# One core, a masked attention readout and a spline lookup: last key products behind the next step's first turn, one rank product, and the slice pick ahead of the softmax bias

## The chip, the cores and the metric

The kernel runs on one core of a Trainium2 chip. The time is the device time of one launch in microseconds (us). Five engines work side by side, each with its own list of instructions, and they meet only at semaphores: TensorE (PE in the rows, its weight loads PEld), VectorE (DVE), ScalarE (ACT), GpSimd (POOL) and SyncE (SP), which here only starts transfers.

## The reference, cut to what matters

```python
def xattn(h, m, mask):                      # h: layernorm(x), m: ctx
    s = einsum('bsd,bmd->bsm', h, m) / sqrt(D)
    a = softmax(where(mask, s, -1e30))
    return where(any(mask), a @ m, 0)
def ffn(x, ...):                            # 64 tiles of 16 channels
    xn = layernorm(x) * gamma + beta
    best_cluster = argmax(sign(xn) @ cluster_sigs.T)
    tile = argmax over that cluster's 8 tiles of (sign(xn) @ tile_sigs.T)
    x_slice = the tile's 16 channels of xn  # its min and max over all tokens
    delta = (b + s * x_local) * output_scale[tile]   # a spline in 16 cells
    return x + (zeros with delta in the tile's channels)
x = x + tanh(g_xattn) * xattn(layernorm(x), ctx, mask)
x = x + tanh(g_ffn) * ffn(layernorm(x), ...)
```

x is 16 x 512 x 1024 in float32. Each token's tile is the argmax of an integer score in which, besides the two products of signs, a small rank breaks ties in favour of the lower index.

## The kernel before, in words

A batch is 512 tokens, held as 128 partitions by R = 4 rows of 1024 channels. The 16 batches run through a pipeline of steps numbered -1 to 18. In the step with number s, the batch s - lag is worked on: lag -1 loads and centres the context and turns the first two channel groups of x; lag 0 turns x (groups x0 to x7 of 128 channels, on PE, copied out of PSUM by ACT into XT), multiplies it with the turned context (`score`) and takes statistics of x on DVE (`x_stats`); lag 1 is softmax, readout and its addition to x on DVE (`add_readout`); lag 2 is the second layernorm (`x1_statistics` and `first_rows` on POOL, `third_row` on ACT, `last_row` on DVE), its turning on PE (`turn_h`), the signs (ACT, into SG) and the key products (`key`); lag 3 picks the tile from the keys (`pick` on DVE), gathers its 16 channels by six levels of predicated copies (`gather`) and keeps running extremes.

The order on each engine is written out by hand in its function `step`. PE's turns share three PSUM banks in the fixed order `ORDER`; `turn_x(st, 2)` takes the bank that h6 held, so it waits only for ACT's reading of h6. `key(st, c)` waits until ACT has read the turned channel group c. Before the key products of group 0, two products of one row each (L1010, `KC` and `KONE`) put the rank into the bank of the keys. KC is made in `constants()` in step 0 from two integer patterns of GpSimd.

The places that the prediction steps through, by their lines: on DVE the largest score (MX, L1304), the softmax bias (NBIAS, L1307), which needs GpSimd's 1/sigma of x (RX, L674), the largest key (KINT, L1354), the one-hot of the tile (OH, L1355), the key's bits (KBITS, L1359), the twelve predicated copies of `gather` (L1375). On POOL, in the order of a step: the x1 statistics from MEAN (L587) to the two small WV (L593, L594), the power RR (L596), MR (L599), YA (L600), NMR (L601), then the normalised rows XH (L618), COEF (L609), the centred context CC (L629), Y and Y0S, the first output X (L667, four rows), the context split CTXH and CTXL (L577, L579), and WL and RX (L673, L674). On PE the turns of x (L960), scores (L981), turns of h (L994), key products (L1012) and readout products (L1049 to L1051). ACT's exponentials (L834) wait for NBIAS.

The path for inputs with keys outside the last 128 (`general`, behind a flag) does not run here.

## Time and profile before

| | us |
|---|---|
| median of 3 runs | 555.97 |
| lowest and highest | 555.46, 559.62 |
| the profiled execution | 556.99 |
| its span, first to last instruction | 554.7 |

| engine | busy us | share of the span |
|---|---|---|
| PE | 447.7 | 81% |
| PEld | 368.0 | 66% |
| DVE | 468.2 | 84% |
| ACT | 367.0 | 66% |
| POOL | 404.6 | 73% |

No engine is busy all the time, and the program has stages: the loads at the start, the steps from about 50 to 426 us, and an end in which the splines are evaluated on DVE and written out. Within the steps the granted TensorE clock is 1.00, behind about 405 us it changes between 1.00 and 0.50. The rows shown further below give the start, the duration and the idle time before an instruction; an engine that shows no idle time over a whole step sets that step's length.

### The profile page before, as it was taken

The numbers are of one execution on the slowest core, as the hardware profiler recorded it, in microseconds if no ns is written. First come the engines' busy times: TensorE is split into PE (matmuls) and PEld (weight loads), VectorE is DVE, ScalarE is ACT, GpSimd is POOL, SyncE is SP. The second block draws the span as 40 slices with busy tenths as digits, with TensorE's granted clock in tenths as the row PEclk, the third lists the DMA queues.
The fourth block names the chain that finished last, engine by engine and source line by source line (L and its number), as shares of the span: only waits on it lengthen the run. The fifth ranks groups of instructions, "written<-read, shape, count | busy, mean of one in ns | idle before, by whom it ended". The sixth has DMA issues, their size and how long they took to land.

```text
span 554.7 us, 10698 instructions
## 1 busy us (share of the span) xinstructions
PE 447.7 (81%) x3576; PEld 368.0 (66%) x3576; DVE 468.2 (84%) x960; ACT 367.0 (66%) x687; POOL 404.6 (73%) x508
## 2 busy tenths in 40 slices
PE   1997999999999999999999999899976846667200
PEld 0995888888797878788888978797855612222000
DVE  3327889999889989988989898999989698999990
ACT  1464797878787787879797877778666776223100
POOL 2052788898989888898989898978826601767784
PEclk9999999999999999999999999999987865688655
DMA  7851081735354453718173635343000000000093
GB/s 278 299 200 40 1 322 75 274 147 210 149 195 172 171 199 145 301 43 324 70 287 120 227 152 191 153 152 152 2 0 2 1 1 1 7 4 7 6 352 111
DMA packets 19384, 76.85 MB, mean 139 GB/s; under 512 B 6064, under 2 KB 7040, under 8 KB 17280
## 3 DMA queue, kind: packets, MB, share of 16 engines
q1 hardware_dynamic: 17376, 75.73, 35.7%
q0 software_dynamic: 1664, 0.43, 0.4%
q8 instruction: 29, 0.48, 0.3%
q14 instruction: 27, 0.22, 0.1%
q10 hardware_dynamic: 288, 0.00, 0.0%
HBM read 42.17 MB, written 33.98 MB: 137 GB/s over the span
## 4 chain that ended last, share of the span: by engine, by line
POOL 26%; PE 26%; DVE 23%; issue 16%; ACT 7%; DMA 1%; POOLq 0%; ACTq 0%; DVEq 0%
PE PS L981 8%; POOL X L667 5%; POOL out_dram L709 4%; PE PS L960 4%; DVE X L1344 3%; ACT SG L746 3%; DVE XH L1572 3%; POOL MR L599 3%; DVE ST L1394 3%; PE PS L1049 3%; POOL XH L618 2%; PE PS L994 2%; DVE XH L1375 2%; ACT X L821 2%; DVE XH L1563 2%
## 5 line engine op out<-in xcount | busy, mean ns | idle before, releaser
L981 PE MATMUL PS<-CT,XT 128*128 128x128 f32 x1024 | 135.2, 278 | 0.6 <-ACT XT L746 0.6
L746 ACT ACTIVATE SG<-PS,GB 128x512 f16<-128x512 f32 x128 | 92.8, 773 | 56.3 <-PE PS L994 55.0
L981 PEld LDWEIGHTS PS<-CT,XT 128*128 128x128 f32 x1024 | 123.9, 192 | 4.7 <-issue 3.8
L1375 DVE COPY_PREDICATED XH<-KBITS,XH 128x1024 f32<-128x1024 int32 (+2 forms) x192 | 96.5, 578 | 1.8 <-DVE XH L1375 0.6
L1344 DVE SCALAR_TENSOR_TENSOR X<-PS,COEF,X 128x1024 f32<-128x1024 f32 x64 | 81.8, 1277 | 16.5 <-PE PS L1051 14.5
L709 POOL DMA_INDIRECT out_dram<-XH,IDX x52 | 61.5, 1182 | 32.8 <-DVE XH L1582 18.2
L1394 DVE BATCH_NORM_STATS2 ST<-X 128x6 f32<-128x512 f32 x128 | 81.6, 681 | 4.0 <-DMA X<-in_x_dram 4.0
L746 ACT ACTIVATE XT<-PS 128x512 f32<-128x512 f32 x128 | 73.3, 605 | 10.3 <-PE PS L960 8.6
L960 PE MATMUL PS<-IDENT,X 128*128 128x128 f32 x512 | 78.4, 278 | 0.0
L994 PE MATMUL PS<-IDENT,XH 128*128 128x128 f32 x512 | 75.4, 281 | 1.7 <-ACT XH L781 1.1
L810 ACT ACTIVATE JUNK<-X 128x1024 bf16<-128x1024 f32 x64 | 67.8, 1059 | 6.7 <-DVE X L1344 6.7
L667 POOL TENSOR_SCALAR X<-X,YA,YC 128x1024 f32<-128x1024 f32 x52 | 69.0, 1345 | 3.9 <-POOL YC L655 3.9
L1049 PE MATMUL PS<-CTXH,PTH 128*128 128x512 f32 x128 | 57.1, 446 | 12.8 <-DVE X L1344 11.1
L994 PEld LDWEIGHTS PS<-IDENT,XH 128*128 128x128 f32 x512 | 59.0, 143 | 11.7 <-issue 5.2
L960 PEld LDWEIGHTS PS<-IDENT,X 128*128 128x128 f32 x512 | 59.2, 143 | 0.5
L1051 PE MATMUL PS<-CTXH,PTL 128*128 128x512 f32 x128 | 51.4, 402 | 0.0
L1050 PE MATMUL PS<-CTXL,PTH 128*128 128x512 f32 x128 | 51.1, 399 | 0.0
L618 POOL TENSOR_SCALAR XH<-X,RR,NMR 128x1024 f32<-128x1024 f32 x31 | 46.2, 1495 | 3.3 <-POOL NMR L601 3.2
L1131 PE MATMUL PS<-SPA,OHT 128*128 128x512 bf16 x64 | 31.8, 496 | 19.7 <-DVE XH L1563 17.2
L893 ACT ACTIVATE XH<-PS 128x1024 f32<-128x1024 f32 x16 | 16.4, 1023 | 41.4 <-PE PS L1132 36.3
L596 POOL TENSOR_TENSOR RR<-WV,HALFNEG 128x8 f32<-128x8 f32 x16 | 40.3, 2521 | 2.9 <-POOL WV L594 2.9
L579 POOL TENSOR_TENSOR CTXL<-CTX,CTXH 128x1024 fp32r<-128x1024 f32 x16 | 38.6, 2413 | 2.9 <-POOL CTXH L577 2.9
(166 smaller groups left out, 844.9 us busy)
## 6 DMA issues: line engine op xcount, KB each, us to landing
X<-in_x_dram SPq DMA_DIRECT2D x16, 2048.0 KB, 8.1
out_dram<-X SPq DMA_DIRECT2D x64, 512.0 KB, 2.9
CTX<-in_ctx_dram SPq DMA_DIRECT2D x16, 512.0 KB, 8.8
out_dram<-XH,IDX POOLq DMA_INDIRECT x52, 2.1
SLOPE<-L_ffn_spline_slopes_dram SPq DMA_DIRECT2D x1, 64.0 KB, 4.7
XN<-_L_ffn_spline_bases_dram SPq DMA_DIRECT2D x1, 64.0 KB, 2.3
XN<-L_ffn_spline_slopes_dram SPq DMA_DIRECT2D x1, 64.0 KB, 2.3
G<-in_g_xattn_dram ACTq DMA_DIRECT2D x1, 0.5 KB, 2.9
```

The costliest lines, as they stand in the source:

```text
L618: nc.gpsimd.tensor_scalar(normed_rows(st, 2)[:, i, :], X[:, st.row_slot(2), i, :], RR[:, 1, i:i + 1], NMR[:, i:i + 1], ALU.mult, ALU.add). ...
L667: nc.gpsimd.tensor_scalar(rows, rows, YA[:, k, i:i + 1], YC[:, k, i:i + 1], ALU.mult, ALU.add).then_inc(y0_ready, 1)
L709: nc.gpsimd.indirect_dma_start(out_rows, bass.IndirectOffsetOnAxis(ap=IDX[:, t:t + 1], axis=0), FIN[:, t, :], None).then_inc(scattered, 16)
L746: nc.scalar.activation(out, source, function, **more).then_inc(bank_free, 1)
L810: nc.scalar.activation(JUNK[:, :], X[:, st.row_slot(lag), i, :], ACT.Square, accum_out=SQ[:, i:i + 1]).then_inc(squares, 1)
L960: last = nc.tensor.transpose(dst[:, i * P:(i + 1) * P], X[:, st.row_slot(lag), i, c * P:(c + 1) * P], IDENT[:, :])
L981: mm = nc.tensor.matmul(keys[:, i, :], XT[:, c % 4, i * P:(i + 1) * P], CT[:, c, :], start=False, stop=(c == NC - 1 and i == R - 1))
L994: last = nc.tensor.transpose(dst[:, i * P:(i + 1) * P], normed_rows(st, 2)[:, i, c * P:(c + 1) * P], IDENT[:, :])
L1049: nc.tensor.matmul(banks[:, h, :], PTH[:, rows], CTXH[:, k, cols], start=True, stop=False)
L1344: nc.vector.scalar_tensor_tensor(X[:, k, i, :], readout_banks(st, i).rearrange("p n d -> p (n d)"), COEF[:, i:i + 1], X[:, k, i, :], ALU.mult,
L1375: chain.mark(nc.vector.copy_predicated(rows[:, half, D - width:D], KBITS[:, half, n:n + 1].to_broadcast([P, R // 2, width]), rows[:, half, ...
L1394: chain.mark(nc.vector.bn_stats(ST1[:, i, h, :], X[:, st.row_slot(0), i, h * HALF:(h + 1) * HALF]))
```

## The change

Three edits. On PE, the key products of the last channel group (`key(..., NC - 1)`) leave the end of a step and stand in the next one, behind its first turn of x. The two rank products of one row become one product of two rows; for it DVE makes KC with two rows in `constants()`, by four small operations and an addition, in scratch that lies in SG. On DVE, `softmax_bias` is split: the largest score stays at the head of the step, `pick` (without KBITS) comes next, and the bias itself and KBITS follow.

```diff
--- before.py
+++ after.py
@@ -241,9 +241,10 @@
         GB = sb("GB", [P, 2 * NC], F32)
         KW = sb("KW", [P, TC], F32)
         KWS = sb("KWS", [P, NC, TC], F16)
-        KCI = [PT[0:1, 256 * n:256 * (n + 1)].bitcast(I32) for n in range(2)]
-        KC = sb("KC", [1, 2, R * NT], F16)
-        KONE = sb("KONE", [1, P], F16)
+        KCI = [PT[0:2, 256 * n:256 * (n + 1)].bitcast(I32) for n in range(2)]
+        KCF = [SG[0:2, n, :].bitcast(F32) for n in range(2)]
+        KC = sb("KC", [2, R * NT], F16)
+        KONE = sb("KONE", [2, P], F16)
         IDX = sb("IDX", [P, TT], I32)
         TOKI = IDX
         TOK = sb("TOK", [P, TT], F32)
@@ -335,6 +336,7 @@
         gates_in = sem("gates_in")
         padded = sem("padded")
         consts = sem("consts")
+        ranks = sem("ranks")
         mask_f32 = sem("mask_f32")
         setup_t = sem("setup_t")
         mask_t = sem("mask_t")
@@ -1006,8 +1008,7 @@
                         pe.wait_ge(setup_done, 1)
                     if c == 0:
 
-                        for n in range(2):
-                            nc.tensor.matmul(PS[:, 7, 0:R * NT], KONE[:, :], KC[:, n, :], start=(n == 0), stop=False)
+                        nc.tensor.matmul(PS[:, 7, 0:R * NT], KONE[:, :], KC[:, :], start=True, stop=False)
                     for i in range(R):
                         mm = nc.tensor.matmul(KEYP[:, i, TC * c:TC * (c + 1)], SG[:, c, i * P:(i + 1) * P],
                                               KWS[:, c, :], start=False,
@@ -1075,6 +1076,8 @@
 
             def step(st):
                 turn_x(st, 2)
+                if st.number() > LAGS[0]:
+                    key(st.previous(), NC - 1)
                 score(st, 0)
                 turn_x(st, 3)
                 score(st, 1)
@@ -1113,7 +1116,6 @@
                         turn_onehot(st)
                     if last_at(st, 2) and i == 2:
                         look_up(st)
-                key(st, NC - 1)
 
             steps(pe, step)
 
@@ -1205,8 +1207,13 @@
 
             def constants():
                 dve.wait_ge(consts, 17)
+                nc.vector.tensor_copy(KCF[0], KCI[0]).then_inc(ranks, 1)
+                nc.vector.tensor_copy(KCF[1], KCI[1]).then_inc(ranks, 1)
+                dve.wait_ge(ranks, 2)
                 for n in range(2):
-                    nc.vector.tensor_copy(KC[:, n, :], KCI[n])
+                    nc.vector.tensor_scalar(KCF[n], KCF[n], IDENT[0:2, n:n + 1], None, ALU.mult).then_inc(ranks, 1)
+                dve.wait_ge(ranks, 4)
+                nc.vector.tensor_tensor(KC[:, :], KCF[0], KCF[1], ALU.add)
                 nc.vector.memset(KONE[:, :], 1.0)
                 nc.vector.tensor_copy(TOK[:, :], TOKI[:, :])
                 nc.vector.tensor_copy(IDENTB[:, :], IDENT[:, :])
@@ -1295,14 +1302,18 @@
             with dve.Else():
                 dve.wait_ge(flag_ready, 1)
 
-            half_ready, run_ready = [0, 0], [0]
+            half_ready, run_ready, largest_ready = [0, 0], [0], [0]
             chain = Chain(dve, v_chain, {0: 11, 1: 1, 3: 19}, NB, made[0], v_apart)
+
+            def largest_score(st):
+                if st.on(1):
+                    dve.wait_ge(scores_full, st.batch(1) + 1)
+                    chain.mark(nc.vector.tensor_reduce(MX[:, :], SN[st.batch(1) % 2], AX_X, ALU.max))
+                    largest_ready[0] = chain.local
 
             def softmax_bias(st):
                 if st.on(1):
-                    dve.wait_ge(scores_full, st.batch(1) + 1)
-                    chain.link(nc.vector.tensor_reduce(MX[:, :], SN[st.batch(1) % 2], AX_X, ALU.max))
-
+                    chain.wait(value=largest_ready[0])
                     dve.wait_ge(rstd_x, st.batch(1) + 1)
                     nc.vector.scalar_tensor_tensor(NBIAS[:, :], MX[:, :], -1.0, RX[:, st.slot(1), :],
                                                    ALU.mult, ALU.mult).then_inc(bias_ready, 1)
@@ -1346,9 +1357,6 @@
                                                    ALU.add, accum_out=SM[:, i:i + 1]).then_inc(x1_row, 1)
 
             def pick(st):
-
-
-
                 if st.on(3):
                     dve.wait_ge(keys_full, st.batch(3) + 1)
                     chain.link(nc.vector.tensor_reduce(KINT[:, :], KEYP, AX_X, ALU.max))
@@ -1356,6 +1364,9 @@
                                             KEYP.unsqueeze(2).to_broadcast([P, R, 2, NT]),
                                             KINT[:, :].unsqueeze(2).unsqueeze(3).to_broadcast([P, R, 2, NT]),
                                             ALU.is_equal).then_inc(onehot, 1)
+
+            def pick_bits(st):
+                if st.on(3):
                     chain.mark(nc.vector.tensor_tensor(KBITS[:, :, :],
                                                        KINT[:, :].unsqueeze(2).to_broadcast([P, R, 6]),
                                                        BITS[:, :].unsqueeze(1).to_broadcast([P, R, 6]),
@@ -1437,10 +1448,12 @@
 
             def step(st):
                 chain.begin(st)
-                softmax_bias(st)
+                largest_score(st)
                 if last_at(st, 2):
                     last_row(st)
                 pick(st)
+                softmax_bias(st)
+                pick_bits(st)
                 x_stats(st, 0)
                 if last_at(st, 1):
                     gather(st, range(0, 2))
```

The names in the orders below are those of the lines above; what an instruction waits for stands in brackets.

PE, around the boundary between two steps in the steady part; L994, L1012, L960, L978 and L981 of before are L996, L1013, L962, L980 and L983 of the change. Before:

```order
L994 MATMUL PS<-IDENT,XH 128x128 [waits bank_free]
L994 MATMUL PS<-IDENT,XH 128x128 x3
L960 MATMUL PS<-IDENT,X 128x128 [waits bank_free]
L960 MATMUL PS<-IDENT,X 128x128 x3
L1012 MATMUL PS<-KWS,SG 128x8 [waits bank_free]
L1012 MATMUL PS<-KWS,SG 128x8 x3
L1012 MATMUL PS<-KWS,SG 128x8 [waits bank_free]
L1012 MATMUL PS<-KWS,SG 128x8 x3
L960 MATMUL PS<-IDENT,X 128x128 [waits bank_free]
L960 MATMUL PS<-IDENT,X 128x128 x3
L978 MATMUL PS<-MROW,BATCH 128x512 [waits exps,bank_free]
```

And with the change:

```order
L996 MATMUL PS<-IDENT,XH 128x128 [waits bank_free]
L996 MATMUL PS<-IDENT,XH 128x128 x3
L962 MATMUL PS<-IDENT,X 128x128 [waits bank_free]
L962 MATMUL PS<-IDENT,X 128x128 x3
L1013 MATMUL PS<-KWS,SG 128x8 [waits bank_free]
L1013 MATMUL PS<-KWS,SG 128x8 x3
L962 MATMUL PS<-IDENT,X 128x128 [waits bank_free]
L962 MATMUL PS<-IDENT,X 128x128 x3
L1013 MATMUL PS<-KWS,SG 128x8 [waits bank_free]
L1013 MATMUL PS<-KWS,SG 128x8 x3
L980 MATMUL PS<-MROW,BATCH 128x512 [waits exps,bank_free]
```

The products of the last channel group have changed places with the turn of x2; everything ahead of them and behind them stands as before.

DVE, the head of a step in the steady part. Before:

```order
L1344 SCALAR_TENSOR_TENSOR X,SM<-PS,COEF,X 128x1024 [waits o_full]
L1304 TENSOR_REDUCE MX<-PS 128x4 [waits scores_full]
L1307 SCALAR_TENSOR_TENSOR NBIAS<-MX,RX 128x4 [waits rstd_x,v_chain]
L1354 TENSOR_REDUCE KINT<-PS 128x4 [waits keys_full]
L1355 TENSOR_TENSOR OH<-PS,KINT 128x512 [waits v_chain]
L1359 TENSOR_TENSOR KBITS<-KINT,BITS 128x24
L1394 BN_STATS ST<-X 128x6 [waits rstd_x,x_in3]
```

And with the change:

```order
L1362 TENSOR_REDUCE KINT<-PS 128x4 [waits keys_full]
L1363 TENSOR_TENSOR OH<-PS,KINT 128x512 [waits v_chain]
L1318 SCALAR_TENSOR_TENSOR NBIAS<-MX,RX 128x4 [waits rstd_x,v_chain]
L1370 TENSOR_TENSOR KBITS<-KINT,BITS 128x24
L1405 BN_STATS ST<-X 128x6 [waits rstd_x,x_in3]
```

MX still stands ahead of these rows. The largest key and the one-hot now stand ahead of the bias, which waits for GpSimd; the bits, the statistics and, behind them, the copies stay behind the bias.

## Rows read from the trace of the kernel before

**Rows 1.** The page's first part: busy time, share of the span, instructions.

```profile
PE 447.7 (81%) x3576; PEld 368.0 (66%) x3576; DVE 468.2 (84%) x960; ACT 367.0 (66%) x687; POOL 404.6 (73%) x508
```

**Rows 2.** The waits of the whole span: who waited for whom, total, times, longest.

```profile
DVE NBIAS L1307 <- POOL RX L674: 14.6, 14, 3.1
...
DVE MX L1304 <- PE PS L981: 9.7, 1, 9.7
...
PE PS L1012 <- ACT SG L746: 8.4, 23, 0.4
```

**Rows 3.** Timeline of POOL, 254 to 285 us: start, duration, line, [idle before <-releaser].

```profile
256.97 0.19 POOL L673 TENSOR_SCALAR WL<-MV 128x4 f32<-128x4 f32 x1
...
260.51 1.67 POOL L596 TENSOR_TENSOR RR<-WV,HALFNEG 128x8 f32<-128x8 f32 x1 [0.18 <-POOL WV L594]
262.36 3.19 POOL L599 TENSOR_TENSOR MR<-RR,MEAN 128x4 f32<-128x4 f32 x1 [0.18 <-POOL RR L596]
...
266.14 0.19 POOL L601 TENSOR_SCALAR NMR<-MR 128x4 f32<-128x4 f32 x1 [0.19 <-POOL YA L600]
266.54 3.45 POOL L618 TENSOR_SCALAR XH<-X,RR,NMR 128x1024 f32<-128x1024 f32 x2 [0.21 <-POOL NMR L601]
...
282.43 0.20 POOL L673 TENSOR_SCALAR WL<-MV 128x4 f32<-128x4 f32 x1
```

**Rows 4.** Timeline of DVE, the same step.

```profile
256.33 0.69 DVE L1304 TENSOR_REDUCE MX<-PS 128x4 f32<-128x512 f32 x1
258.48 0.17 DVE L1307 SCALAR_TENSOR_TENSOR NBIAS<-MX,RX 128x4 f32<-128x4 f32 x1 [1.46 <-POOL RX L674]
258.57 0.41 DVE L1354 TENSOR_REDUCE KINT<-PS 128x4 int32<-128x256 f32 x1
...
260.91 5.58 DVE L1375 COPY_PREDICATED XH<-KBITS,XH 128x1024 f32<-128x1024 int32 x12
...
267.32 1.54 DVE L1321 TENSOR_SCALAR XH<-X,RR,NMR 128x1024 f32<-128x1024 f32 x1
```

**Rows 5.** Timeline of PE, the same step.

```profile
257.06 0.26 PE L1012 MATMUL PS<-KWS,SG 128*128 128x8 f16 x4 [0.41 <-ACT SG L746]
257.17 0.64 PE L960 MATMUL PS<-IDENT,X 128*128 128x128 f32 x4
...
271.91 0.39 PE L1010 MATMUL PS<-KC,KONE 1*128 1x256 f16 x2
```

**Rows 6.** Timeline of ACT, the same step: the first exponential.

```profile
258.89 0.47 ACT L834 ACTIVATE PR<-PS,NBIAS,RX 128x128 f32<-128x128 f32 x1
```

**Rows 7.** Timeline of DVE, 359 to 386 us: a step of the other kind.

```profile
360.43 0.18 DVE L1307 SCALAR_TENSOR_TENSOR NBIAS<-MX,RX 128x4 f32<-128x4 f32 x1 [0.24 <-POOL RX L674]
...
362.88 7.33 DVE L1375 COPY_PREDICATED XH<-KBITS,XH 128x1024 f32<-128x1024 int32 x12
...
385.74 0.17 DVE L1307 SCALAR_TENSOR_TENSOR NBIAS<-MX,RX 128x4 f32<-128x4 f32 x1 [0.23 <-POOL RX L674]
```

**Rows 8.** Timeline of POOL, the same step of the other kind.

```profile
362.90 2.78 POOL L596 TENSOR_TENSOR RR<-WV,HALFNEG 128x8 f32<-128x8 f32 x1 [0.18 <-POOL WV L594]
```

**Rows 9.** Timeline of POOL, 230 to 245 us: a step with a long power.

```profile
234.35 6.12 POOL L596 TENSOR_TENSOR RR<-WV,HALFNEG 128x8 f32<-128x8 f32 x1 [0.18 <-POOL WV L594]
...
241.33 0.19 POOL L601 TENSOR_SCALAR NMR<-MR 128x4 f32<-128x4 f32 x1 [0.19 <-POOL YA L600]
241.73 2.96 POOL L618 TENSOR_SCALAR XH<-X,RR,NMR 128x1024 f32<-128x1024 f32 x2 [0.21 <-POOL NMR L601]
```

**Rows 10.** Timeline of DVE, 77 to 79 us: the bias in step 3.

```profile
78.01 0.16 DVE L1307 SCALAR_TENSOR_TENSOR NBIAS<-MX,RX 128x4 f32<-128x4 f32 x1
```

**Rows 11.** Timeline of POOL, 412 to 422 us: the last readout's step.

```profile
414.85 1.06 POOL L593 TENSOR_SCALAR WV<-VAR 128x4 f32<-128x4 f32 x1 [0.20 <-POOL VAR L591]
...
417.24 1.90 POOL L596 TENSOR_TENSOR RR<-WV,HALFNEG 128x8 f32<-128x8 f32 x1 [0.18 <-POOL WV L594]
```

**Rows 12.** Timeline of DVE, the same stretch.

```profile
414.55 3.71 DVE L1375 COPY_PREDICATED XH<-KBITS,XH 128x1024 f32<-128x1024 int32 x4
```

## The prediction

> **What bounds the kernel now.** I read the page's first part first: DVE, PE and POOL are all busy for 73 to 84% of the span [rows 1], and no engine stands out. The list of waits shows what the change aims at: DVE waits 14.6 us in 14 places between the largest score and the bias for GpSimd's RX, and PE 8.4 us in 23 places for ACT ahead of key products [rows 2]. Whether such waits cost anything is told by the timelines of one step.
>
> In the step from 257 to 282 us, POOL goes from WL at 256.97 to the next WL at 282.43 with no idle time over 0.4 us: the step is POOL's, 25.46 us long [rows 3]. DVE idles 1.46 us ahead of NBIAS and then does KINT and OH, which did not need RX [rows 4]. PE idles 0.41 us for ACT ahead of the last key products, with the turn of x2 standing behind them [rows 5]. So both waits lie in engines that POOL's length covers here.
>
> But POOL's length is not its own work. MR, four elements a partition, takes 3.19 us; it began 0.25 us into the second of DVE's predicated copies, which run from 260.91 to 266.49 [rows 3, 4]. In another step the power RR takes 6.12 us in place of 1.67 [rows 3, 9], in a third 2.78 [rows 8]. Both powers began within 0.03 us of the first copy's start (I compared all 16 steps: power 0.4 us ahead of the copies, 1.67 us, 7 steps; at the same moment, 2.78 us in 4 and 6.12 in 2; the rest lie at the two ends). POOL and DVE hold each other up, and what the change moves is exactly the moment of the copies against the power.
>
> There are two kinds of steps. In POOL's (7 of them), the copies take 5.6 us. In the other kind, the power is released early, POOL's rows start before the copies end, and the copies take 7.33 us; DVE then shows no idle time but 0.24 us, and the step is DVE's: from NBIAS at 360.43 to 385.74, 25.31 us [rows 7]. The two kinds are equally long, so a gain on one engine alone meets the other one's length at once. The twelve periods from NBIAS at 78.01 to 385.74 are 25.64 us on average [rows 7, 10].
>
> **The change, part by part.** The sum is made against the profiled execution, 556.99 us, which is 1.0 us above the median of the runs, 555.97.
>
> KINT and OH ahead of the bias. In POOL's steps NBIAS stays where RX puts it (258.48), since KINT and OH take 0.41 and 0.69 us and fit into the hole of 1.46 us. KBITS, the statistics and the copies come 1.1 us less 0.1 earlier: from NBIAS at 258.48, with KBITS 0.1 and statistics 1.28 behind it, the copies start at 259.86, not 260.91 [rows 4]. The exponentials are not touched: they begin at 258.89, behind ACT's own work [rows 6]. DVE gets 1.05 us per step, but POOL has no idle time to take it in. What counts is POOL. Its WV pair stands just before the power at 260.51 [rows 3], so now the second WV and the power begin with copies running. The nearest rows are those of the last readout's step: copies from 414.55, a WV begun 0.30 us in took 1.06 us, and the power begun 2.69 us in took 1.90, that is 0.23 of waiting [rows 11, 12]. Against them stands MR, held until about 4.4 us after the copies' start in 6 of the 7 POOL's steps in which it began 1.45 us in, or nearly (3.0 us in the seventh). So with the WV released 1.35 us in, the power begins 1.55 us in. If it is let in at 3.0 us it ends at 4.7, MR, YA and NMR (about 0.9 us) end at 5.6: 265.5 us in this step, 0.8 earlier than NMR's end of 266.33 [rows 3]. If it is held till 4.4 it ends at 6.1 and NMR at 7.15 (as in rows 9, where 241.33 + 0.19 is 7.2 us behind the power's start, which is the copies'): 267.0, later by 0.7; the rows then cost 2.96 us [rows 9] and not 3.45 [rows 3], so a POOL's step is longer by 0.25. I take the middle, -0.28 us, for 7 steps: -1.9. Bounds: -0.8 x 12 and +0.25 x 12.
>
> In DVE's steps nothing is gained: the hole ahead of NBIAS is 0.24 us and KINT waited for the key products just as long [rows 7]. NBIAS now stands behind OH, out of the hole, and delays the copies by its place in the queue, 0.1 us. Six steps (those with powers of 2.78 and 6.12 us): +0.6. The two steps with a power of 6.12 us are followed by periods of 26.91 and 26.59 us, 1.45 and 1.13 over a POOL's step. With the copies 0.1 us later in DVE's steps the power has a start of about 0.12 us over them instead of 0.03 the other way, half way to the 0.4 at which no power was long. I take half of the excess back: -1.3.
>
> Key products behind x2's turn. The turn needs h6's bank, long free; it fills PE's 0.41 us, and the key products start when ACT is done, as before, at most 0.1 us later, so KINT is not late [rows 5]. PE reaches the scores 0.4 us earlier. In both kinds of steps that only lengthens waits of PE further on, since add_readout and POOL set the pace. In the first two steps, where PE is the bound, and only there, it may be worth something: with the rank product -0.3.
>
> One rank product. The pair takes 0.39 us, one product of this shape 0.27 [rows 5]: 0.12 us for each of 16 batches. 14 lie in covered stretches; the last two, in the end where PE and ACT alternate, are on the path: -0.2. The five more small operations in `constants` in step 0, each bounded by KINT's 0.41 us, cost under 2.1 us; DVE waits 9.7 us for the first scores behind them [rows 2, 4]: nothing.
>
> Last readout's step: NBIAS is 1.4 us later, exponentials 0.7 us, but PTL waits for DVE's copies there; DVE is 0.1 later: +0.1.
>
> Sum: -1.9 + 0.6 - 1.3 - 0.3 - 0.2 + 0.1 = -3.0, 554.0 us for the profiled execution, **553.0 us** for the median.
>
> The Trainium skill (SBUF — State Buffer, section "Who interferes with whom") says that VectorE and GpSimd have one port pair in common, that whoever starts first holds it for its whole instruction, and the other blocks. By this rule a POOL operation waits for the end of the one copy it meets, at most 1.3 us, and every power would be let in early; that is the first rival. The trace agrees for the powers of 2.78 us and speaks against it for those of 6.12 and MR's 3.19, which sat through five ends of copies.
>
> **The rivals.** *GpSimd is let in at the next end of a copy, in every step.* Then each POOL's step loses 0.8 us, rows start at 5.8 us behind the copies' start, after these have ended at 5.6, and neither kind of stretching is left. DVE's step would be 25.31 - 1.75 (copies 5.58 for 7.33 [rows 4, 7]) + 0.1 = 23.7, with a slower last row (1.54) [rows 4] up to 24.4, POOL's 24.66; POOL's is the longer: 12 x (25.64 - 24.66) = 11.8 us, 544 to 545 us; if half of the steps do it, 549. For it speaks the last readout's step [rows 11], against it MR's six of seven.
>
> *GpSimd is held in every step* (mechanism as above, rows 9): 12 steps of 25.46 + 0.25 = 25.71 instead of 25.64: +0.8, and the rest of the sum -0.4: 556 us. No change.
>
> *The hole closes in on KINT.* If ACT's reading of h7 isn't what the last key products wait for but PE's queue, they come a whole turn (0.64 us) [rows 5] later, and DVE's steps take it: 6 x 0.6 = 3.6, 558 us. It would be within 1%.
>
> *Slower.* The power meets the first copy in every step, and POOL loses what it lost in the steps like rows 9, where ACT's squares and DVE's addition end together: each period is 26.6 us and not 25.64. 12 x 0.95 = 11.4 us, 567. It decides when the copies start between 0 and 0.1 us ahead of the power in all steps; in POOL's steps they will be 0.65 ahead, which speaks against it. Half of the steps give 561.5.
>
> **How the numbers follow.** 1% is 5.6 us; less than that a comparison of this kernel can hardly tell from no change. Chances: the mixed case 0.48, at 553.0; let in early 0.24 (most of it below 550.4, a little at 551); held 0.12 at 556; KINT late 0.07 at 558; slower 0.09, 561 to 567. Faster by over 1%: 0.24, with the lower edge of the mixed case 0.27. Slower by over 1%: 0.08. Within: 0.65. The range reaches from half the first rival to the late KINT: 546.5 to 558.5.
>
> **What would show it.** In the new profile the wait of NBIAS for RX falls from 14.6 us to under 5, with OH before it; PE's wait for ACT ahead of the last key products goes; copies start 0.6 us ahead of the power in POOL's steps. The power's and MR's durations decide between the cases: a power of about 3.1 us and MR under 0.6 is the first rival, a power of 4.5 to 6 the held case, a median KINT start later than 0.4 us behind MX the third. The forecast is wrong if the average period leaves 25.0 to 25.9 us.

## The result and the profile after

| | before | with the change |
|---|---|---|
| median, us (20 runs each) | 557.19 | 553.45 |
| lowest to highest | 553.67 to 560.58 | 543.64 to 557.65 |
| the profiled execution | 556.99 | 549.96 |
| its span | 554.7 | 547.6 |

The medians differ by 3.7 us, 0.7%. The ratio of the fast runs, 0.986 (95% interval 0.983 to 0.989), counts only runs within 1.5% of a kernel's fastest, which are 7 of the changed kernel's 20, and so makes the gain look larger than it is. I read the gain from the medians (drawing anew from the 20 runs of each kernel gives 1.3 to 6.5 us for 95% of the draws) and take the spread of 14 us as a second result. The profiled execution is one of the faster ones, 3.5 us under the median.

The page's first part, which answers to [rows 1]:

```profile
PE 438.5 (80%) x3558; PEld 367.0 (67%) x3560; DVE 477.1 (87%) x963; ACT 366.3 (67%) x687; POOL 394.0 (72%) x508
```

DVE is busy 9 us longer and POOL 10.6 us shorter. The waits of the whole span (who waited for whom, total, times, longest) answer to [rows 2]:

```profile
PE PS L1050 <- DVE X L1355: 15.9, 27, 1.0
...
POOL COEF L611 <- DVE REC L1343: 11.9, 13, 2.6
...
DVE KINT L1362 <- PE PS L1013: 4.8, 15, 0.3
...
PE PS L1013 <- ACT SG L748: 3.8, 12, 0.4
...
DVE NBIAS L1318 <- POOL RX L676: 3.3, 2, 3.1
```

NBIAS waits in 2 places in place of 14. PE's wait ahead of key products is 3.8 us in place of 8.4. POOL waits for DVE ahead of COEF in 13 steps (before in 6, 6.8 us), and PE for `add_readout` in 27 places (before in 18, 11.1 us): DVE now sets the pace. One wait is new: ahead of KINT, DVE waits for the key products in 15 places (4.8 us), before in one (0.4).

Timeline of DVE in one step, with the columns of [rows 4]:

```profile
280.39 0.69 DVE L1311 TENSOR_REDUCE MX<-PS 128x4 f32<-128x512 f32 x1
281.41 0.42 DVE L1362 TENSOR_REDUCE KINT<-PS 128x4 int32<-128x256 f32 x1 [0.33 <-PE PS L1013]
281.87 0.69 DVE L1363 TENSOR_TENSOR OH<-PS,KINT 128x512 bf16<-128x512 f32 x1
282.48 0.15 DVE L1318 SCALAR_TENSOR_TENSOR NBIAS<-MX,RX 128x4 f32<-128x4 f32 x1
...
283.83 7.25 DVE L1386 COPY_PREDICATED XH<-KBITS,XH 128x1024 f32<-128x1024 int32 x12
...
307.75 0.15 DVE L1318 SCALAR_TENSOR_TENSOR NBIAS<-MX,RX 128x4 f32<-128x4 f32 x1
```

PE at the head of the same step: the last key products follow x2's turn with no idle time, where before PE idled 0.41 us [rows 5].

```profile
280.56 0.64 PE L962 MATMUL PS<-IDENT,X 128*128 128x128 f32 x4
281.12 0.26 PE L1013 MATMUL PS<-KWS,SG 128*128 128x8 f16 x4
```

And POOL in the same step:

```profile
283.78 1.67 POOL L598 TENSOR_TENSOR RR<-WV,HALFNEG 128x8 f32<-128x8 f32 x1 [0.18 <-POOL WV L596]
285.63 0.76 POOL L601 TENSOR_TENSOR MR<-RR,MEAN 128x4 f32<-128x4 f32 x1 [0.18 <-POOL RR L598]
...
287.82 0.48 POOL L603 TENSOR_SCALAR NMR<-MR 128x4 f32<-128x4 f32 x1 [0.19 <-POOL YA L602]
288.51 2.53 POOL L620 TENSOR_SCALAR XH<-X,RR,NMR 128x1024 f32<-128x1024 f32 x2 [0.21 <-POOL NMR L603]
...
291.96 0.20 POOL L611 TENSOR_TENSOR COEF<-REC,TGV 128x4 f32<-128x4 f32 x1 [0.93 <-DVE REC L1343]
```

This is the kind of step that the prediction called DVE's: POOL's rows begin 2.6 us before the copies from 283.83 end, the copies take 7.25 us, and the period (from one MX or NBIAS to the next) is 25.27 us. Before, it was the rarer kind. In this execution eleven of the twelve steps from 77 to 381 us are of it (in the twelfth MR is held 2.89 us, the rows start behind the copies, these take 5.62 us, and the period is 24.60). The power begins 0.05 us ahead of the copies, where before it began 0.01 to 0.03 us behind their start [rows 7, 8]. It took 1.67 us in eleven of the twelve and 2.82 in the one that began at -0.03.

Where the 7.1 us of span went, by the starts of MX: up to the third MX 0.4 (77.3 to 76.9; in the kernels without PE's edits it lies anywhere from 76.3 to 77.3, so this is not the gain of an edit); over the next twelve periods 3.3 (307.5 to 304.2); the last full period before the end 3.4 (27.3 to 24.0); from the last MX to the end nothing (142.6 us in both). The windows of that last period, of before and then of the change (length; busy time of each engine with its instructions; granted clock; DMA share; GB/s):

```profile
384.80:412.10 27.30, 24.48 (x198) 20.92 (x195) 24.92 (x49) 18.50 (x38) 15.72 (x24) 0.94 0.01 2
```

```profile
381.10:405.10 24.00, 22.73 (x197) 19.75 (x194) 23.22 (x51) 18.42 (x38) 17.08 (x26) 1.00 0.01 2
```

In it stands one more meeting of DVE and POOL. In before CAND (L1427) overlaps POOL's CTXL, in the change CAND (L1438) comes 0.64 us ahead of it. DVE and POOL of before:

```profile
401.04 2.38 DVE L1427 TENSOR_TENSOR CAND<-RUN,V 128x512 f32<-128x512 f32 x1
```

```profile
400.44 2.42 POOL L579 TENSOR_TENSOR CTXL<-CTX,CTXH 128x1024 fp32r<-128x1024 f32 x1 [0.18 <-POOL CTXH L577]
```

and of the change:

```profile
396.87 0.99 DVE L1438 TENSOR_TENSOR CAND<-RUN,V 128x512 f32<-128x512 f32 x1
```

```profile
397.51 2.62 POOL L581 TENSOR_TENSOR CTXL<-CTX,CTXH 128x1024 fp32r<-128x1024 f32 x1 [0.18 <-POOL CTXH L579]
```

The 3.4 us add up from DVE's rows. The copies are 1.8 us shorter (7.35 to 5.57) and CAND 1.4; three additions waited 0.3, 1.0 and 0.4 us for readout products before and none does after; against that, two small operations behind the copies are 1.5 us longer together. The wait of 1.0 us has a history: behind the long CAND the addition came late, PE idled 1.24 us for it, and at 404.9 the granted clock fell to 0.50 (1.2 GHz) for 3.4 us; readout products then took 0.63 us, not 0.39.

### The profile page after: what moved, and what is told of

It reads as the page before. It is cut to its first block, busy times and chain, and to the rows that moved or that the text cites. A ratio compares the mean times of both kernels' runs of the same rounds, so it can differ in the third digit from the quotient of the medians.

```text
span 547.6 us, 10667 instructions
## 1 busy us (share of the span) xinstructions
PE 438.5 (80%) x3558; PEld 367.0 (67%) x3560; DVE 477.1 (87%) x963; ACT 366.3 (67%) x687; POOL 394.0 (72%) x508
## 4 chain that ended last, share of the span: by engine, by line
DVE 45%; PE 26%; issue 17%; ACT 5%; POOL 4%; DMA 1%; DVEq 0%; ACTq 0%; POOLq 0%
DVE XH L1386 8%; DVE ST L1405 7%; DVE X L1355 6%; PE PS L983 5%; PE PS L962 5%; POOL out_dram L711 4%; PE PS L1050 4%; DVE RUN L1447 4%; DVE XH L1585 3%; PE PS L996 3%; PE PS L1052 3%; PE PS L1051 3%; DVE XH L1576 2%; ACT X L823 2%; DVE XN L1424 2%
## 5 line engine op out<-in xcount | busy, mean ns | idle before, releaser
L983 PE MATMUL PS<-CT,XT 128*128 128x128 f32 x1024 | 135.2, 278 | 0.3 <-ACT XT L748 0.3
L983 PEld LDWEIGHTS PS<-CT,XT 128*128 128x128 f32 x1024 | 123.9, 192 | 4.4 <-issue 3.8
L1386 DVE COPY_PREDICATED XH<-KBITS,XH 128x1024 f32<-128x1024 int32 (+2 forms) x192 | 107.1, 629 | 1.4 <-DVE XH L1386 0.3
L962 PE MATMUL PS<-IDENT,X 128*128 128x128 f32 x512 | 78.1, 278 | 0.0
L996 PE MATMUL PS<-IDENT,XH 128*128 128x128 f32 x512 | 73.2, 276 | 1.1 <-ACT XH L783 1.1
L669 POOL TENSOR_SCALAR X<-X,YA,YC 128x1024 f32<-128x1024 f32 x52 | 67.9, 1320 | 3.9 <-POOL YC L657 3.9
L996 PEld LDWEIGHTS PS<-IDENT,XH 128*128 128x128 f32 x512 | 58.3, 140 | 8.8 <-issue 1.3
L962 PEld LDWEIGHTS PS<-IDENT,X 128*128 128x128 f32 x512 | 59.2, 143 | 0.4
L620 POOL TENSOR_SCALAR XH<-X,RR,NMR 128x1024 f32<-128x1024 f32 x31 | 42.5, 1377 | 3.2 <-POOL NMR L603 3.2
L1133 PE MATMUL PS<-SPA,OHT 128*128 128x512 bf16 x62 | 29.1, 469 | 19.1 <-DVE XH L1576 19.1
L631 POOL TENSOR_SCALAR CC<-CTX,NMC 128x1024 f32<-128x1024 f32 x16 | 24.5, 1529 | 25.4 <-ACT JUNK L773 25.1
```

The lines of the kernel that those rows point to most:

```text
L669: nc.gpsimd.tensor_scalar(rows, rows, YA[:, k, i:i + 1], YC[:, k, i:i + 1], ALU.mult, ALU.add).then_inc(y0_ready, 1)
L962: last = nc.tensor.transpose(dst[:, i * P:(i + 1) * P], X[:, st.row_slot(lag), i, c * P:(c + 1) * P], IDENT[:, :])
L983: mm = nc.tensor.matmul(keys[:, i, :], XT[:, c % 4, i * P:(i + 1) * P], CT[:, c, :], start=False, stop=(c == NC - 1 and i == R - 1))
L996: last = nc.tensor.transpose(dst[:, i * P:(i + 1) * P], normed_rows(st, 2)[:, i, c * P:(c + 1) * P], IDENT[:, :])
L1386: chain.mark(nc.vector.copy_predicated(rows[:, half, D - width:D], KBITS[:, half, n:n + 1].to_broadcast([P, R // 2, width]), rows[:, half, ...
```

## The experiments

Theory P: the gain is DVE's order alone, through the moment at which the twelve copies start against POOL's small operations. Rival Q: PE's edits and the shorter wait for RX carry it. Each variant is compared with the kernel before, run on the same chip in the same session (its median was 557.35, 556.08 or 557.13 us). The changed kernel did not run again in these sessions, so variants of it are compared with it through the kernel before. I call an operation of POOL *let in* when it goes ahead at the end of the copy that it meets, and *held* when it goes ahead only some copies later.

**PE's key products moved, alone** (on the kernel before):

```diff
                 turn_x(st, 2)
+                if st.number() > LAGS[0]:
+                    key(st.previous(), NC - 1)
                 score(st, 0)
...
-                key(st, NC - 1)
```

> Only PE's last key products are moved behind the next step's first turn. Theory P: PE is covered by DVE and POOL, so the steps keep 25.3 to 25.5 us, single powers of 6.1 us stay possible and the time is within 1 us of before. Rival Q: 0.4 us in each of 12 steps, about 5 us less.

Measured 558.05 us (12 runs) against 557.35, ratio 1.000 (0.997 to 1.004).

**The one rank product, alone:**

```diff
-                        for n in range(2):
-                            nc.tensor.matmul(PS[:, 7, 0:R * NT], KONE[:, :], KC[:, n, :], start=(n == 0), stop=False)
+                        nc.tensor.matmul(PS[:, 7, 0:R * NT], KONE[:, :], KC[:, :], start=True, stop=False)
```

> Only the rank rows are one product, with the operations that make its operand. Both theories: within 1 us of before (0.12 us for each of 16 batches on PE, two of them on the path).

557.65 us, ratio 1.000 (0.996 to 1.003). In the old order neither edit of PE's list is worth anything that can be measured.

**DVE's order, alone:**

```diff
-                softmax_bias(st)
+                largest_score(st)
                 if last_at(st, 2):
                     last_row(st)
                 pick(st)
+                softmax_bias(st)
+                pick_bits(st)
```

> Only the order on DVE is changed (largest score, pick, bias, bits); PE's key products and the two rank products are as before. Theory P (the moment): the gain comes from the predicated copies starting just behind GpSimd's power instead of at the same moment or in front of it. Then this kernel shows powers of 1.67 us in nearly all steps, steps of 25.3 us throughout, no period of 26.6 or 26.9, and 3 to 5 us less than before. Rival Q (PE's wait): the gain is PE's 0.4 us per step, from the key products behind the next turn; then this kernel is within 1 us of before.

554.35 us against 557.35, ratio 0.995 (0.991 to 0.998): the gain of the medians, 3.0 us, is the whole one to within 0.7. The signs that I gave for theory P did not come with it: five of the twelve periods are 26.6 us, and only three powers stand 0.05 us ahead of the copies. Its trace shows what the change's own does only once (at 384.59): a third kind of step, in which the first WV begins 0.04 us ahead of the copies. POOL of this kernel, two such steps:

```profile
284.34 4.75 POOL L593 TENSOR_SCALAR WV<-VAR 128x4 f32<-128x4 f32 x1 [0.20 <-POOL VAR L591]
...
292.12 0.19 POOL L601 TENSOR_SCALAR NMR<-MR 128x4 f32<-128x4 f32 x1 [0.19 <-POOL YA L600]
```

```profile
310.95 1.38 POOL L593 TENSOR_SCALAR WV<-VAR 128x4 f32<-128x4 f32 x1 [0.20 <-POOL VAR L591]
312.41 1.09 POOL L594 TENSOR_SCALAR WV<-VAR 128x4 f32<-128x4 f32 x1
313.69 1.90 POOL L596 TENSOR_TENSOR RR<-WV,HALFNEG 128x8 f32<-128x8 f32 x1 [0.18 <-POOL WV L594]
...
316.57 0.19 POOL L601 TENSOR_SCALAR NMR<-MR 128x4 f32<-128x4 f32 x1 [0.19 <-POOL YA L600]
```

and DVE's copies in the two:

```profile
284.38 5.62 DVE L1382 COPY_PREDICATED XH<-KBITS,XH 128x1024 f32<-128x1024 int32 x12
```

```profile
310.99 5.58 DVE L1382 COPY_PREDICATED XH<-KBITS,XH 128x1024 f32<-128x1024 int32 x12
```

The same operation at the same moment, to 0.01 us, is held until the seventh copy in one step and let in at the end of the first in the other. NMR ends 7.9 and 5.8 us behind the copies' start, and the periods are 26.6 and 24.9 us. In this execution it was held in five steps and let in in four (behind 410 us left out). In one more, at 155 us, the first WV passed and the second, begun 0.21 us into the first copy, was held for 4.44 us.

**A memset of eight elements behind KBITS**, in the kernel before (DVE's order as it was):

```diff
                     half_ready[:] = [chain.local, chain.local]
+                    nc.vector.memset(PAD[:, :], 0.0)
```

> The kernel before with one memset of 8 elements on DVE behind the key's bits, which moves the predicated copies some 0.05 to 0.1 us later. Nothing else is changed, so DVE has more to do. Theory P: in DVE's steps the power now starts before the copies and takes 1.67 us, the steps of 26.6 and 26.9 us go, and the kernel is 2 to 4 us faster than before. Rival (the hole): the reordering gained because DVE worked through its wait for RX; then this kernel is not faster, 0 to 1 us slower.

554.15 us against 557.35, ratio 0.995 (0.992 to 0.998). A dead operation gives what the change gives, so a gain of this size is no proof that the new order as such is better. And it did not come by the step that I wrote: the copies moved by only 0.01 to 0.02 us against the power, whose duration stayed 2.78 to 2.82 us in eleven steps. What changed in its trace is how often something was held: one power of 6.14 where before had two, and one step with the power at -0.40 and a slow MR behind it where before had seven; most periods are 25.3 to 25.4 us, where before's were 25.46. With one trace for each kernel that is a reading and not a proof: the trace of the kernel with the one rank product, which gained nothing, had only three steps with the power at -0.40.

**The same memset in the changed kernel:**

> The changed kernel with one memset of 8 elements on DVE behind the key's bits, which moves the predicated copies 0.06 us or so later against GpSimd. Theory P: GpSimd's WV in POOL's steps and its power in DVE's steps then start 0.1 us before the copies and no longer at their start; the held WV of 4.7 us and its steps of 26.6 us become rare, the spread of the single runs gets smaller and the time falls by 1 to 3 us against the change. Rival (chance alone): nothing changes in the mix of steps and the time stays within 1 us of the change, 553 to 554 us.

552.78 us (12 runs, 550.75 to 555.42) against 556.08, ratio 0.996 (0.992 to 0.999). The gain over the kernel before, 3.3 us, is the change's (3.7) and not 1 to 3 us more; the spread falls from 14 us in 20 runs to 4.7 in 12, so the short and the long runs are both gone. In its trace the first WV at -0.04 takes 0.23 us each time (three steps), and no WV and no power takes over 2.5 us. From such a WV to the next step's WV it is 24.65 us, but from MX to MX 25.4: POOL has a short step there, DVE has not.

**Statistics between the large copies** (the changed kernel; one `bn_stats` behind each of the first two copies, none ahead):

```diff
                             half_ready[h] = chain.local
+                            if between and n == 0:
+                                between(h)
```

> The changed kernel with the two statistics of row 0 standing between the large predicated copies (copy, statistics, copy, statistics, copies) instead of ahead of them. The same work on DVE; statistics read one operand and may leave GpSimd its turn. Theory P: GpSimd gets in behind each large copy, nothing is held over 1.4 us, POOL's steps become 24.6 to 25.0 us and the kernel 5 to 8 us faster than before. Rival (any busy DVE holds GpSimd): WV or power is held for 4 us or more in most steps, the kernel is as slow as before or slower.

558.69 us, ratio 1.004 (1.000 to 1.007): the whole gain lost. The power begins 0.05 us behind the start of the ten smaller copies and is held in ten steps; their periods are 26.1 to 26.5 us (the last one 25.2). POOL and DVE of this kernel:

```profile
288.31 3.69 POOL L598 TENSOR_TENSOR RR<-WV,HALFNEG 128x8 f32<-128x8 f32 x1 [0.18 <-POOL WV L596]
```

```profile
288.26 3.22 DVE L1386 COPY_PREDICATED XH<-KBITS,XH 128x512 f32<-128x512 int32 x10
```

**POOL's normalised rows wait for the gathered slice** (the changed kernel), so that they can't stretch the copies:

```diff
                     wait_apart(pool, factors, st.batch(2) + 1, p_apart)
+                    if st.on(3) and not (last_at(st, 2) or last_at(st, 1)):
+                        wait_apart(pool, gathered, st.batch(3) + 1, p_apart)
```

> The changed kernel in which GpSimd's normalised rows wait until the predicated copies of the same step are done. It takes away what makes the copies 7.3 us long in DVE's steps. Theory: DVE gets back 1.7 us per step, POOL gives up about 1 us and has some 1.3 us of waits to take it from: steps of 24.6 to 25.0 us, 3 to 8 us less than before. Rival: POOL has no room and the step becomes POOL's with 25.4 us or more; then the time is that of before.

548.46 us (7 runs, 543.09 to 550.09) against 556.08, ratio 0.987 (0.982 to 0.992). The copies take 5.6 us in all steps but one (5.9), WV at -0.04 is let in all eleven times of the profiled (fastest) execution, and the periods are 24.55 to 24.97 us.

**Statistics behind the copies** (the changed kernel), so that the copies start 1.2 us earlier and neither WV nor the power stands at their start:

```diff
-                x_stats(st, 0)
                 if last_at(st, 1):
                     gather(st, range(0, 2))
                 else:
                     gather(st, range(0, 6))
+                x_stats(st, 0)
```

> The changed kernel with the statistics of row 0 behind all predicated copies, so that these start 1.2 us earlier, in front of GpSimd's small operations. The step of the forecast that is tested: an operation of GpSimd that begins within a copy is either held for about 4.4 us or let in at the copy's end. Held: steps of 26 to 27 us, 560 us and more. Let in at each end: steps of 24.6 to 25.0, 545 to 550.

548.84 us (6 runs, 546.35 to 549.82), ratio 0.986 (0.981 to 0.991). POOL of this kernel, with copies running from 279.28 to 284.89:

```profile
279.41 1.25 POOL L592 TENSOR_SCALAR SQM<-SQ 128x4 f32<-128x4 f32 x1
280.85 0.99 POOL L593 TENSOR_TENSOR VAR<-SQM,MSQ 128x4 f32<-128x4 f32 x1 [0.18 <-POOL SQM L592]
282.03 0.45 POOL L595 TENSOR_SCALAR WV<-VAR 128x4 f32<-128x4 f32 x1 [0.20 <-POOL VAR L593]
282.56 0.51 POOL L596 TENSOR_SCALAR WV<-VAR 128x4 f32<-128x4 f32 x1
283.25 1.96 POOL L598 TENSOR_TENSOR RR<-WV,HALFNEG 128x8 f32<-128x8 f32 x1 [0.18 <-POOL WV L596]
```

Five operations begin with a copy running, and each is let in at that copy's end. This is so in eleven steps running: it speaks against my reading that an operation begun within the run of copies is held until late in it. The time is that of "let in", but the periods are not: ten of them are 25.0 to 25.2 us, where I expected 24.6 to 25.0. NMR ends 6.95 us behind the copies' start, since each of five operations waits in turn. Another small operation, MSQ, does stand at the start, 0.03 us ahead of the first copy, and takes its free 0.20 us in all eleven.

**Both together:**

> The changed kernel with both: GpSimd's normalised rows wait for the end of the copies, and the statistics of row 0 stand behind the copies. If the two gains (548.5 and 548.8 us) have different causes (rows that stretch the copies; WV and power that meet their start), they add up to some degree: steps of 24.3 to 24.6 us and 541 to 546 us. If they are one and the same (any early start of the copies keeps GpSimd's rows out of them), the time is that of either, 547 to 549 us.

549.98 us (549.38 to 552.29), ratio 0.988 (0.985 to 0.991): no more than either alone. One first WV, begun 1.54 us behind the copies' start, was held 3.18 us; the others were let in at the next end.

**The rows' wait in the kernel before:**

> The kernel before, with nothing but the wait of GpSimd's rows for the end of the copies. Theory P2: in before, POOL's steps have no room (copies start late, behind MR's begin), DVE idles 1.4 us ahead of the bias, so keeping the rows out of the copies leaves POOL's length at 25.4 us: 555 to 558 us, no gain without the new order on DVE. Rival: the stretched copies were the whole loss, and this kernel too goes to 549 us.

557.33 us against 557.13, ratio 1.001 (0.999 to 1.004), with periods of 25.6 us. The hole ahead of NBIAS stays, and POOL's length, rows included, sets the step. The wait is worth something only in the new order of the changed kernel.

**The rows' wait and the memset in the changed kernel:**

> The changed kernel with the rows' wait and the memset of 8 elements ahead of the copies. If what is left of the spread (543 to 550 us) is WV starting 0.04 us ahead of the first copy and being held for 4.7 us or let in after 1.4, then 0.06 us more between them ends it: all runs within 3 us of one another and at 543 to 545 us. If not, as with the wait alone, 548.5.

**543.41 us** (6 runs, 541.40 to 544.91) against 557.13, ratio 0.976 (0.973 to 0.979). Its median is the lowest of all, 13.7 us under the kernel before. POOL of this kernel, with DVE's copies from 277.85:

```profile
277.81 0.23 POOL L596 TENSOR_SCALAR WV<-VAR 128x4 f32<-128x4 f32 x1 [0.20 <-POOL VAR L594]
278.11 1.07 POOL L597 TENSOR_SCALAR WV<-VAR 128x4 f32<-128x4 f32 x1
279.37 2.51 POOL L599 TENSOR_TENSOR RR<-WV,HALFNEG 128x8 f32<-128x8 f32 x1 [0.18 <-POOL WV L597]
...
282.80 0.19 POOL L604 TENSOR_SCALAR NMR<-MR 128x4 f32<-128x4 f32 x1 [0.19 <-POOL YA L603]
284.10 3.34 POOL L623 TENSOR_SCALAR XH<-X,RR,NMR 128x1024 f32<-128x1024 f32 x2 [1.11 <-DVE XS L1400]
```

Ten of its twelve periods are 24.57 to 24.78 us; the other two are 25.36 and 25.91, the latter with a power of 4.63 us.

**DVE's order and the rows' wait, without PE's two edits:**

> Only the order on DVE and the rows' wait; PE's last key products and the two rank products as before. With steps of 24.6 us PE (24.5 us busy in 25.5 before) is as close to its end as DVE, so if PE's two edits are worth anything it is here: 0.2 to 0.5 us per step, 3 to 6 us more than with them, 551 to 554. If DVE still sets the step, 548 to 549 as with them.

554.25 us (12 runs, 550.30 to 560.16), ratio 0.994 (0.991 to 0.998), against 548.46 with PE's edits (in the session before). A part of that looks like PE's own: a step in which WV takes 1.38 us is 24.9 to 25.1 us long here and 24.5 to 24.9 in the kernel with PE's edits. The other part is that WV was held in four steps of this execution and a power of 6.17 us stands in a fifth, and nothing of the kind in the other. Whether that is PE's doing or chance is not settled. Two of the four steps follow each other, and in the second, behind the held WV, PE idled for POOL's rows:

```profile
194.28 1.06 PE L996 MATMUL PS<-IDENT,XH 128*128 128x128 f32 x8 [1.98 <-POOL XH L620]
```

and at 195.6 the granted clock fell to 0.50 (1.2 GHz) for 6.8 us. The columns are those of the windows above:

```profile
197.00:202.00 5.00, 5.00 (x25) 4.22 (x25) 2.36 (x5) 2.08 (x5) 4.70 (x5) 0.50 0.41 168
```

The two periods, from the MX at 152.67 to that at 208.59, take 55.9 us, 2.7 more than twice 26.6: a held WV can cost more than its own 1.7 us. In the traces of the other kernels the clock stays at 1.00 through these steps.

## Why the prediction came near, point by point

The time: 553.0 forecast, 553.45 measured. That they are so near is in part luck: the sum started from 555.97, the median of three runs, where 20 gave 557.19, and its gain of 3.0 us is smaller than the 3.7 measured; the two cancel. And the sum's terms fit less well than their total, as follows.

**The waits.** NBIAS below 5 us (3.3), PE's wait (halved, not gone) and KINT (begins 0.33 us behind MX's end, so not late) came as said. That these waits were covered and not worth their 14.6 and 8.4 us was right: PE's edits alone gave 1.000 twice, and DVE's order alone 3.0 us.

**PE's edits at nothing** held for the old step of 25.46 us. It seems not to hold for short ones: where it is 24.95 us, the step of the kernel with PE's edits is some 0.3 shorter, about 4 us over twelve steps (an estimate from one trace of each). I had named the cover (POOL and `add_readout`) but not priced the case that it shrinks.

**POOL's steps, -1.9.** The moment was right: the copies start 1.05 us earlier, which puts the first WV, 1.09 us ahead of them before, at -0.04, as in all nine such steps of DVE's order alone. The step that failed is the next one, that this WV passes and only the second is held. In the kernels with the memset just this happens (second WV to 1.33 us, power from 1.52, where I had 1.35 and 1.55), the power ends at 4.03, NMR at 5.1, and with the rows' wait, where such steps follow one another, the period is the first rival's 24.66 to within 0.1. Without the memset the first WV itself is caught, and is either let in (NMR ends at 5.8, 24.9 us) or held 4.7 us: 26.6 us, 0.9 above the 25.71 that I gave as the worst. The second WV alone was held once, at 155 us of DVE's order alone; that step was 26.1 us long. So my bounds for this term, -0.8 and +0.25 a step, should have been -0.85 and +1.15 (24.6 and 26.6 against 25.46), and the middle of them hits the median only because both ends occur. The change's 14 us of spread fit to this, with 1.7 us a step between the two outcomes, but that is argued: only one execution has a trace, and the held steps of the others can't be counted.

**DVE's steps, +0.6.** The delay of 0.07 us is there (copies 3.45 us behind MX's start, 3.38 before), the lengthening is smaller: periods 25.25 to 25.38 against 25.16 to 25.31 for most steps of this kind [rows 7], perhaps because power and MR then meet the copies at another point and the copies take 7.25 and not 7.33 us. What I missed is that the kind of step would spread. The forecast kept seven steps POOL's; in the profiled execution none of the twelve is, and POOL waits for REC. The ten ordinary periods fell from 25.42 to 25.33 us on average, -0.9 us where I had -1.3 (-1.9 + 0.6).

**Long steps, -1.3.** Of two (26.91, 26.59) one is left (26.38), and one step is short (24.60): together these two fell from 53.5 to 50.98 us, by 2.5. The one that is left has nothing to do with a long power (2.82 us): in it CAND took 1.44 us and not 0.67, and DVE idled 0.50 behind TK. No power was long in the change's trace; but the reason I gave, the distance from the copies' start, isn't enough. Its number was wrong too: 0.1 us later than 0.03 behind is 0.07 ahead, not 0.12, and the trace has 0.03 to 0.06. And at the same -0.05, in the kernel with DVE's order and the rows' wait, one power took 6.17 us.

**The sign "copies 0.6 us ahead of the power in POOL's steps"** did not show: what the 1.05 us brought to the copies' start was WV, and in the change's trace in one step only, at 384.59.

**The small terms**, -0.3, -0.2 and +0.1, are not confirmed: up to the third MX the profiled execution is 0.4 us shorter, which is within what kernels without PE's edits show, and behind the last MX it is as long as before.

**Smaller slips of the working.** Half of the first rival's 11.8 us off 555.97 is 550.1 us and not 549, and the lower edge of the range, 546.5, has no working. Of the seven steps that I called POOL's, the one with copies from 209.06 had MR let in early and copies of 7.29 us: it is of the other kind. The powers of 6.12 us sat through six ends of copies, MR through five.

**Not in the sum at all:** the last full period, -3.4 us of the profiled execution. Its length goes with its copies. Where they took 7.3 us, it was 25.9 us in one kernel and 27.1 to 27.3 in three (CAND 2.4 to 2.7 us in all four), and those three are the ones in which the granted clock fell to 0.50 within it. Where they took 5.6 us, it was 24.0 to 25.7 in nine, without such a fall. That the profiled execution had the short kind looks like luck, and is most of what it lies below the median.

**The rule of the Trainium skill** (SBUF — State Buffer, "Who interferes with whom") says that the engine that issues first has the shared ports for its whole instruction and the other is blocked. The prediction read it as a wait for one instruction at most. The traces agree with that reading with the statistics behind the copies, in eleven steps running (1.25 us for work of 0.22), and for WV where it took 1.38 us, if the copy had the ports first; by the recorded starts WV was 0.04 us ahead. They do not agree at the very start of a run of copies (4.7 us of WV, 6.1 of the power, 3.7 with statistics between), nor for MR 0.25 us into the second copy (3.2 us). And where an operation was held it always ended at the same place: in all 57 cases of the fourteen traces in which a small operation of POOL lost over 1.6 us, it was let in at the seventh copy, the first of the size 128x128, 4.43 to 4.51 us behind the first copy's start (5.7 with two statistics of 0.6 us in between). The prediction put "let in early" at 0.24; as a steady state it needed the memset and the rows' wait beside the change.

Open: why an operation of POOL's that begins within 0.05 us of the first copy's start is held in one step and let in at the next end in another, with nothing different in the rows; why a held one is let in at the seventh copy and not before; whether PE's edits have a part in it; and why a memset of 0.07 us, hidden beside the statistics, lets the first WV through, when the recorded starts differ by 0.01 us at most.

## What to carry to other kernels

Where two engines hold each other up, the place of a small operation against the start of the other's run of instructions is worth more than its work: here a WV of 0.23 us takes 0.23, 1.38 or 4.75 us, and a dead memset moves the median of the kernel before by 0.5%. A filler operation like this memset is therefore a cheap control for a reordering: if it gives the same gain, the gain is no proof of the order. Before pricing a reordering, list what will stand at that start afterwards, and price the worst outcome for each. Then give the two engines separate times by a wait (rows behind the gathered slice), and check it over many runs, since one trace shows one of several outcomes; and don't discard edits that are covered today without trying them again once the cover is shorter.

## What the runs showed of the hardware

- A predicated copy of 128x1024 elements on DVE holds off POOL. With the statistics behind the copies, operations of POOL that begin while it runs end at about its end: 1.25, 0.99 us for work of 0.22, 0.20.
- At the start of a run of such copies (-0.04 us) an operation of 0.23 us took 1.38 us or 4.70 to 4.75 us, in one execution and at equal distances; with the memset it took 0.23. Held operations went ahead 4.43 to 4.51 us behind the first copy's start, in every kernel whose copies follow one another directly.
- DVE's CAND, from two operands in memory, took 0.67 us free and 2.38 us beside POOL's CTXL of 2.42 us.
- A statistic (`bn_stats`, one operand) on DVE did not hold POOL off: placed between the large copies, it ran beside POOL's VAR (at 286.21 us of that kernel), which took its free 0.20 us.
- POOL's two rows of 128x1024, where they ran into the copies, went with copies of 7.3 us for the twelve; kept out by a wait, 5.6 us.
- In DVE's order with the rows' wait, PE idled 1.98 us for POOL's rows up to 194.28, and at 195.6 its granted clock fell to 0.50 (1.2 GHz) for 6.8 us.
- POOL's power of eight elements a partition took 1.67 us free in every kernel.
